# Graph attention with residual and LayerNorm: the engine programs' block closed without GpSimd's drain

### Which function is being tuned?

```python
q = (x[sub] @ Wq.T + bq).reshape(-1, HEADS, DK)
k = (x[obj] @ Wk.T + bk).reshape(-1, HEADS, DK)
att = ((q * k).sum(-1) / np.sqrt(DK)).T
scores = jnp.zeros((HEADS, n, n)).at[:, sub, obj].set(att)
scores = jnp.where((1.0 - adj).astype(bool)[None], -jnp.inf, scores)
scores = scores.at[:, di, di].set(1e-07)
factor = jax.nn.softmax(scores, axis=2).sum(axis=0) / HEADS
out = layernorm(x + factor @ x)
```

### What does the change do?

The block in which the engine programs stand is opened with `no_gpsimd_drain=True`. At the end of the block the other four engines still drain, all five still meet at a barrier made of semaphores, and GpSimd's own drain ahead of that barrier is left out. No wait, transfer or computation inside the engine programs differs; SyncE still waits for the 16 stores and for the scatter.

```diff
-        block = ctx.enter_context(nc.Block())
+        block = ctx.enter_context(nc.Block(no_gpsimd_drain=True))
```

### What does the profiler show before the change?

The page is one execution under the profiler, slowest core; times in us unless marked ns, Lnnn a source line. Parts: engine busy times, 40 slices in busy tenths (PEclk is TensorE's granted clock), DMA queues, the critical chain, the costliest instruction groups (busy, mean ns, idle before and its releaser), DMA issues.

```text
span 169.7 us, 2365 instructions
## 1 busy us (share of the span) xinstructions
PE 147.6 (87%) x808; PEld 110.0 (65%) x808; DVE 102.6 (60%) x260; ACT 89.2 (53%) x122; POOL 91.6 (54%) x95
## 2 busy tenths in 40 slices
PE   6999899999998999999999999999999999634100
PEld 2567688877776787687878778777788854231000
DVE  2477499935588993699447433897773630376600
ACT  3233424012899879889997048895138157005000
POOL 6777888878777787777777777760040002000020
PEclk9999999999999999999999999999999999996555
DMA  5999999999999681369107960313136515000010
GB/s 135 257 324 340 348 345 373 389 410 398 400 360 384 212 333 44 113 216 251 41 4 197 383 225 4 125 64 124 62 105 247 209 39 200 16 0 0 6 62 0
DMA packets 18612, 32.85 MB, mean 194 GB/s; under 512 B 3874, under 2 KB 9634, under 8 KB 17060
## 3 DMA queue, kind: packets, MB, share of 16 engines
q1 hardware_dynamic: 13300, 27.35, 46.0%
q10 hardware_dynamic: 2448, 4.22, 6.8%
q0 software_dynamic: 2848, 1.10, 3.2%
HBM read 23.99 MB, written 8.67 MB: 192 GB/s over the span
## 4 chain that ended last, share of the span: by engine, by line
PE 57%; DVE 16%; DMA 14%; issue 4%; ACT 3%; SPq 2%; POOLq 1%; DVEq 0%
PE main L1069 23%; PE main L1070 22%; DMA xs<-x 8%; DMA a<-adj_blocks 5%; DVE xl L611 3%; DVE folds L618 2%; PE e L1134 2%; PE e L1143 2%; DVE m L614 2%; PE e L1148 2%; DVE folds L633 1%; DVE xs L659 1%; PE e L1162 1%; ACT a L425 1%; PE e L1114 1%
## 5 line engine op out<-in xcount | busy, mean ns | idle before, releaser
L1069 PE MATMUL main<-xh,m 128*128 128x512 f32 x256 | 103.1, 403 | 1.1 <-DVE m L614 1.1
L1070 PE MATMUL main<-xl,m 128*128 128x512 f32 x256 | 100.3, 392 | 0.0
L331 POOL DMA_INDIRECT adjv<-adj,idx x79 | 86.0, 1088 | 24.8 <-issue 23.8
L1069 PEld LDWEIGHTS main<-xh,m 128*128 128x128 f32 x256 | 48.3, 189 | 12.6 <-issue 2.8
L1070 PEld LDWEIGHTS main<-xl,m 128*128 128x128 f32 x256 | 48.4, 189 | 9.3
L425 ACT ACTIVATE a<-a,minus 128x2048 f32<-128x2048 f32 x9 | 18.0, 2001 | 6.7 <-DMA a<-adj_blocks 5.4
L392 ACT ACTIVATE xh<-xs 128x512 fp32r<-128x512 f32 (+1 forms) x11 | 9.1, 827 | 17.9 <-DMA xs<-x 17.9
L427 ACT ACTIVATE m<-a,ones_f 128x2048 fp32r<-128x2048 f32 x9 | 18.1, 2007 | 0.3
L399 ACT ACTIVATE stage<-main 128x512 f32<-128x512 f32 x16 | 9.4, 585 | 16.1 <-PE main L1070 8.2
L633 DVE TENSOR_TENSOR folds<-m 128x1024 bf16<-128x1024 f32 x12 | 14.5, 1217 | 2.7 <-ACT m L427 2.6
L659 DVE SCALAR_TENSOR_TENSOR xs<-main,wrow,xs 128x512 f32<-128x512 f32 x12 | 9.0, 748 | 11.0 <-ACT stage L399 7.4
(11 more groups left out here) (142 smaller groups left out, 112.8 us busy)
## 6 DMA issues: line engine op xcount, KB each, us to landing
a<-adj_blocks SPq DMA_DIRECT2D x12, 1024.0 KB, 10.3
prod_rows<-stage ACTq DMA_DIRECT2D x16, 257.0 KB, 3.7
out<-xs SPq DMA_DIRECT2D x16, 256.0 KB
xs<-x SPq DMA_DIRECT2D x5, 512.0 KB, 9.2
a<-adj_blocks SPq DMA_DIRECT2D x5, 512.0 KB, 10.0
xs<-x SPq DMA_DIRECT2D x6, 256.0 KB, 5.8
a<-adj_blocks SPq DMA_DIRECT2D x6, 256.0 KB, 6.0
adjv<-adj,idx POOLq DMA_INDIRECT x79, 5.8
```

What stands on the lines that cost most here:

```text
L331: g.indirect_dma_start(adjv[:, c:c + 1], None, flat, bass.IndirectOffsetOnAxis(idx[:, c:c + 1].bitcast(u32), 0)).then_inc(adj_lot[lot], 16)
L1069: mm(main[:, t % 4, :], mask, xh[:, k, :], start=(k == 0), stop=False)
L1070: last = mm(main[:, t % 4, :], mask, xl[:, k, :], start=False, stop=(k == T - 1))
```

### How long did it take before?

| | before |
|---|---|
| time, median of 3 runs | 171.72 us (171.04 to 171.74) |
| profiled execution, its own time | 171.49 us |
| profiled execution, span from first to last instruction | 169.7 us |
| TensorE busy | 147.6 us (87%) |
| GpSimd busy | 91.6 us (54%) |
| mean granted TensorE clock | 0.955 |

### What did the forecast say?

From 164.5 to 169.5 us the program was taken to wait for GpSimd's drain alone. Removing it gains 169.5 - 164.5 = 5.0 us: span 164.7, 1.8 outside, time from 171.72 to 166.7 us, range 166.0 to 168.2.

### Faster or slower?

Change in run time: -2.7%.

The changed kernel takes 167.02 us (median of 4 runs, 166.48 to 167.84), against 171.73 us before in the same comparison (171.04 to 172.32). The ratio is 0.9731 with a 95% interval of 0.9673 to 0.9789: it is faster by 2.1 to 3.3%, about 4.7 us. The profiled execution took 166.64 us with a span of 164.9 us, so 1.74 us lie outside the span, against 1.79 us before (171.49 - 169.7).

A forecast was written before the change was run, and what follows sets the result against it.

The forecast's parts named there:

- The two branches at the end: Behind the last computation: GpSimd's drain ending near 169.5 us, SyncE's wait for the scatter until 164.5; gain 5.0 us.
- The last step of the prediction's sum: Whole execution: span of 164.7 us with the same 1.8 us outside it; time from 171.72 to 166.7 us.
- VectorE's drain alone: At the block's end: it starts at 160.2 us and takes 0.589, so no other engine comes after 164.5.
- The rival that the drain's work comes back behind the span: Close of execution: it waits for the 8 us of housekeeping, span shrinks, time stays 171.7 us; within 0.5% chance 0.10.
- the 1.5 us that the upper end of the range allowed: Behind the span: allowance for a part of the drain's work coming back, within the range up to 168.2 us.

### Why was the prediction right?

The cause of the 4.7 us is GpSimd's drain at the end of the block, which kept the program open for 5 us after its last transfer had landed (164.5 to 169.5 us). With that drain alone put back behind the scatter, under the new barrier, the kernel took 171.21 us, a ratio to the kernel before of 0.9975 (0.9945 to 1.0005).

**The two branches at the end.** The prediction set the drain's end (169.5 us) against SyncE's wait for the scatter (over at 164.5 us) and took their difference, 5.0 us, as the gain. That is what happened: in the trace after, SyncE's wait ends last, at 164.6 us, and the span fell from 169.7 to 164.9 us. The 4.8 us differ from 5.0 because the scatter went out 0.1 us later in the profiled execution and the meeting of the engines took 0.3 us behind SyncE instead of 0.2 us behind GpSimd. The time, 167.02 us, lies 0.3 us above the forecast of 166.7, which is inside the spread of the runs (166.48 to 167.84). The last step of the prediction's sum doesn't add up as it stands: a span of 164.7 us and 1.8 us outside it are 166.5 us, which holds for the profiled execution (171.49 - 5.0); 166.7 us is the median of 171.72 less the same 5.0. That no other engine comes later was said from VectorE's drain alone; it holds for the other two as well, as TensorE's ended at 157.7 us and ScalarE's at 159.8.

**The rival that the drain's work comes back behind the span.** The prediction gave as its strongest rival that the work has to be done in every execution and that the close of the execution would wait for it. It fell: 1.79 us lay outside the span before and 1.74 us after. Nothing of the 5 us came back within the measured time, so the 1.5 us that the upper end of the range allowed for it were not needed. The prediction had no row that spoke against this rival, and gave 0.10 to a time that stays; that it fell was shown by the run alone. Whether what the drain does is done later, outside the measured time, no run shows.

**What the drain does, which the prediction left open.** What it does inside no row shows; the runs show by what its time goes. At the end of the program and in GpSimd's idle time, its time behind the last transfer's instruction went with the number of indirect transfers that GpSimd had issued since its last drain: 6.9 us for 83 transfers in the kernel before, 6.8 us for 82 when a drain was put behind the gather of the raw rows, and 3.6 us for 43 when a drain was put halfway through the gathers; (6.9 - 3.6) / 40 = 0.08 us each. Each of these transfers has 128 indices, so a price by transfer and one by row can't be told apart. That this isn't a slow wait for the transfer shows where GpSimd was made to wait for the landing first: the drain still took 6.85 us, with no transfer in flight, and that kernel came to 173.03 us. One run had one transfer left for the drain: it ended at 166.2 us, 1.8 us behind that transfer's instruction and 0.1 behind its landing. The account isn't complete: the drain put halfway through the gathers took 5.1 us behind the last of 40 transfers, where the count gives 3.3 us and the landing came after 3.4, and no run shows why. So the gain here is the drain's 6.9 us less the 1.9 us that passed until SyncE had the scatter's landing anyway (164.5 - 162.57). A linear estimate from these numbers is that with some 24 transfers behind it (1.9 / 0.08) the drain would have ended with the scatter, and leaving it out would have been worth nothing.

**How the scatter's rows are read.** The scatter's instruction ends at 162.57 us in the kernel before (161.58 + 0.99), but the DMA engines are busy with it between 163 and 164 us (0.67, 262 GB/s), and SyncE goes on at about 164.5. So the end of this row isn't the landing of the data. From issue to landing it took 2.7 us, which gives 164.3 us (161.58 + 2.7):

```profile
DMA to landing us min/median/max: 2.7/2.7/2.7
```

### What carries over to other kernels?

At the end of a program, compare each engine's drain with the landing of the last store. Here GpSimd's drain of 8.1 us was worth its distance to that landing (5.0 us in the trace before, 4.7 us in the time), not its length. Behind the scatter's instruction it took 6.9 us with 83 indirect transfers issued (0.08 us each by the drains at the end and in idle time), and this program, which waits for the landing of its stores and its scatter by semaphores, closed in 167.02 us without it. A drain moved into GpSimd's idle time took that time off the end too (168.27 us in one run; the last drain ended 0.1 us behind the scatter's landing), but one that interrupted a stream of gathers others wait for cost more than it returned: put halfway through the gathers it made the kernel 3 us slower (173.93 against 170.98 us, one run each).

### What did the runs show of the hardware that was not expected?

A GpSimd drain with nothing in flight took 6.85 us, behind 83 transfers that had all landed. From the end of the last transfer's instruction, the time of the drain at the end went with the count of the indirect transfers since the last drain: 3.6 us for 43 and 6.9 us for 83. Halfway through the gathers it was 5.1 us for 40, which this count doesn't explain. The row of that drain began while earlier transfers were still being issued (44.9 us, for a stop of 5.8 us that begins at 61.6), so its length of 21.8 us is not the drain's cost. At the start of the program, ahead of GpSimd's first transfer (3.42 us), GpSimd's drain took 0.19 us (line 1344 of the kernel before):

```profile
L1344 POOLq DRAIN  x1: 189/189/189, 0.4 to 0.4; - x1
```

TensorE's granted clock in the late products wasn't the same in every execution: in the run with a second drain behind the gather of the raw rows it was 0.50 from 140 to 143 us, although TensorE had been busy without a gap from 130 to 139 us (9.00 of 9.00 us, at a granted clock of 1.00); in the kernel before it stayed at 1.00 there. Eight products took 5.40 instead of 3.70 us, and the scatter went out 1.8 us later (163.38 against 161.58 us). In the run with a drain halfway through the gathers it was 0.50, 0.50 and 0.52 from 100 to 103 us, behind 4.2 us in which TensorE had waited. What set it off in either run no row shows.
